# Decoder block on eight cores: packed loads in another order, constants made on chip, new orders of the engines

## Chip, cores and metric

The kernel runs on the eight NeuronCores of one Trainium2 chip, every core with the same program and an eighth of the batch. The time is the device time in microseconds of the slowest core. Lower is better.

## The reference

A pre-norm decoder block in fp32 on x of shape (32, 64, 128), 16 heads of 8 channels, batch 32, sequence 64:

```python
x = x + self_attn(layernorm(x), W_Q, W_K, W_V, W_O)            # interleaved rotary, causal softmax
x = x + cross_attn(layernorm(x), ctx, mask, Wq, bq, ...)       # half-split rotary, ALiBi, mask (1,1,64,64)
x = x + ffn(layernorm(x), W_in, b_in, W_out)                   # 8 binary trees of 255 nodes, depth 7
# ffn: logits = x @ W_in.T + b_in; acts = silu(logits); only the nodes on the path that the
# signs of the logits choose are kept; y = (acts * path) @ W_out.T
```

## The kernel before

A core has 256 rows of x, four batch elements, as T = 2 tiles of 128 rows (two elements each). The six passes are three layers times two tiles; a pass g = 2 * layer + tile has four groups j of four heads in the two attention layers.

*Attention.* DVE takes the statistics of x (`take_stats`, `aggregate`, `add_eps`), POOL raises to the power -0.5 (`invert`), DVE normalises (`norm`, L658). PE turns the tile (`turn_x`, L219, needs the identity in SBUF), ACT copies it to SBUF (`get_xT`, L523). PE projects queries, keys and both again with their rows swapped within a head (`project_self`, L226: four weights, so that the rotary embedding is one product with the cosines plus one with the sines, `rotate_self` L671 and L672, added by `add_k` L677 and `add_q` L681). Each key is masked four times, to one head of a group each (`mask_keys`, on DVE L687 and on ACT L557). `biases` writes a group's mask and position bias into its PSUM bank by a product with a bf16 identity, `scores` (L290) adds the products on top. DVE takes the row maximum (`find_max`, L717) and subtracts it (`shift`, L721), PE turns the result (`turn_scores`, L308, PSUM banks turn0 and turn1 in turn), ACT takes exp (`exps`, L562), and `attend` (L325) multiplies by the values, which carry a column of ones for the sum. `invert_sums` and `normalise` (L729, L733), `turn_o`, `get_oT` and `project_o` follow, then `residual` (L639). The keys and values of the cross layer come from ctx: `cross_keys` (L242), read by ACT (`get_cross_keys`, L541) and rotated, added and masked by POOL (L890, L896, L901); `cross_values` (L252), read by ACT in four copies (`get_cross_values`, L528). The cross layer's queries are `cross_queries` (L343) and `cross_swapped` (L350). `set_mask` (DVE, L693) and `spread_mask` (POOL, L883) turn the input mask into 16 heads of bias.

*FFN.* For each of 16 units (tile, tree) PE makes `logits` (L366, two products of fp32), DVE decides (`decide`, L743), ACT takes silu (L583; the table of silu is loaded once, `load_silu`, L574), PE counts agreeing ancestors (`counts`, L382, for two units), DVE picks (`pick`, L756) and PE adds the unit to the output (`out_product`, L391). `add_y` (L761) ends a tile.

*Order.* Every engine runs one list of calls in the order written; semaphores tie the lists. Nothing is reordered at run time: an instruction that waits holds all behind it on its engine. The lists are at L395 to L515 (PE), L588 to L629 (ACT), L763 to L864 (DVE), L914 to L935 (POOL). SP issues all 19 loads at L179 to L197 on one queue. `keep_clock(n, bank)` (L214) issues n products of ones whose results nobody reads; 12 stand at the start, 5 behind the first scores, and one in four other places. `ident_in`, `w_self_in`, ... are one semaphore for a load each (16 when landed).

## Time and profile before

| | us |
|---|---|
| median of the two timed runs (62.44 and 65.51) | 63.98 |
| profiled execution, its own time | 61.71 |
| its span, slowest core (core 4) | 59.9 |
| its fastest core (core 1) | 56.0 |
| busy on core 4: PE, PE weight loads, DVE, ACT, POOL | 51.6, 38.1, 36.9, 26.1, 12.2 |
| loads | 4.10 MB in 2896 packets, 784 of them under 512 B |

The profile is one execution; times in it count from the start of the span, and between the span and the execution's own time lie 1.8 us of start and end. A timeline row gives start, duration, engine, line of the kernel, operation, output and inputs with shapes, a count if rows were merged, and the idle time before it with what released it. Neighbouring matmuls overlap in their durations, so PE's pace is read from starts. PEclk is the granted TensorE clock: 1.00 is 2.4 GHz, 0.50 is 1.2 GHz. DMA rows give the time from issue to landing.

### The profile page before, as it was taken

The numbers are of one execution on the slowest core, as the hardware profiler recorded it, in microseconds if no ns is written. First come the engines' busy times: TensorE is split into PE (matmuls) and PEld (weight loads), VectorE is DVE, ScalarE is ACT, GpSimd is POOL, SyncE is SP. The second block draws the span as 40 slices with busy tenths as digits, with TensorE's granted clock in tenths as the row PEclk, the third lists the DMA queues.
The fourth block names the chain that finished last, engine by engine and source line by source line (L and its number), as shares of the span: only waits on it lengthen the run. The fifth ranks groups of instructions, "written<-read, shape, count | busy, mean of one in ns | idle before, by whom it ended". The sixth has DMA issues, their size and how long they took to land.

```text
span 59.9 us, 1378 instructions; the slowest of 8 cores (56.0 to 59.9 us)
## 1 busy us (share of the span) xinstructions
PE 51.6 (86%) x464; PEld 38.1 (64%) x467; DVE 36.9 (62%) x119; ACT 26.1 (44%) x81; POOL 12.2 (20%) x28
## 2 busy tenths in 40 slices
...
GB/s 0 49 19 184 263 339 242 130 146 334 278 315 293 55 11 0 5 0 0 11 0 0 5 0 0 0 0 0 11 0 0 0 0 0 0 44 0 0 11 44
DMA packets 2902, 4.18 MB, mean 70 GB/s; under 512 B 784, under 2 KB 2192, under 8 KB 2640
## 3 DMA queue, kind: packets, MB, share of 16 engines
q1 hardware_dynamic: 2896, 4.10, 27.1%
...
## 4 chain that ended last, share of the span: by engine, by line
PE 71%; DMA 11%; DVE 9%; SPq 2%; issue 2%; DVEq 0%
PE stream L391 12%; DMA ident<-in_ident 11%; PE score L366 9%; PE stream L325 8%; PE turn L308 7%; PE score L290 7%; PE turn L226 6%; PE turn L366 4%; PE score L382 2%; PE stream L338 2%; PE stream L219 2%; PE score L268 2%; PE score L263 2%; DVE row_max L717 2%; DVE qkT L681 2%
## 5 line engine op out<-in xcount | busy, mean ns | idle before, releaser
L562 ACT ACTIVATE prob<-turn 128x256 f32<-128x256 f32 x16 | 5.7, 383 | 7.1 <-PE turn L308 7.0
L872 POOL TENSOR_TENSOR rstd<-var_eps,half 128x1 f32<-128x1 f32 x6 | 3.3, 552 | 25.5 <-DVE var_eps L654 25.5
L391 PE MATMUL stream<-w_out,pick_r 128*128 128x128 f32 x64 | 8.3, 275 | 0.0
L583 ACT ACTIVATE act_r<-score,b_in 128x128 f32<-128x128 f32 x22 | 6.9, 367 | 2.4 <-DVE dec_r L743 2.3
L391 PEld LDWEIGHTS stream<-w_out,pick_r 128*128 128x128 f32 x64 | 7.7, 192 | 0.0
L717 DVE TENSOR_REDUCE row_max<-score 128x4 f32<-128x256 f32 x16 | 6.4, 416 | 0.7 <-PE score L290 0.7
L523 ACT COPY xT<-stream 128x128 f32<-128x128 f32 x6 | 1.6, 266 | 12.0 <-PE stream L219 12.0
L366 PE MATMUL score<-xT,w_in 128*128 128x128 f32 x44 | 6.8, 281 | 0.0
L214 PE MATMUL score<-const-bfloat16-1.0 128*128 128x512 bf16 x14 | 6.0, 592 | 0.8 <-PEq L1033 0.8
L308 PE MATMUL turn<-ident,shifted 128*128 128x128 f32 x32 | 5.9, 287 | 0.8 <-DVE shifted L721 0.8
L721 DVE TENSOR_TENSOR shifted<-score,row_max 128x256 f32<-128x256 f32 x16 | 6.4, 418 | 0.1
L646 DVE BATCH_NORM_STATS2 stats<-x 128x6 f32<-128x128 f32 x6 | 1.7, 288 | 6.8 <-DMA x<-in_x 6.7
L366 PEld LDWEIGHTS score<-xT,w_in 128*128 128x128 f32 x44 | 5.7, 191 | 0.2
L308 PEld LDWEIGHTS turn<-ident,shifted 128*128 128x128 f32 x32 | 3.4, 141 | 2.9 <-DVE shifted L721 2.0
L756 DVE SCALAR_TENSOR_TENSOR pick_r<-score,act_r 128x256 f32<-128x256 f32 x12 | 4.9, 415 | 0.4 <-PE score L382 0.3
L743 DVE TENSOR_SCALAR dec_r<-score,b_in 127x128 bf16<-127x128 f32 x11 | 3.8, 349 | 1.4 <-PE score L366 1.0
L219 PE MATMUL stream<-ident,xn 128*128 128x128 f32 x6 | 1.9, 321 | 3.0 <-DMA ident<-in_ident 2.8
L214 PEld LDWEIGHTS score<-const-bfloat16-1.0 128*128 128x128 bf16 x15 | 2.0, 137 | 3.5 <-issue 3.5
L583 ACT ACTIVATE act_r<-turn,b_in 128x128 f32<-128x128 f32 x10 | 3.2, 371 | 1.7 <-DVE dec_r L743 1.6
L658 DVE TENSOR_SCALAR xn<-x,mean_var,rstd 128x128 f32<-128x128 f32 x6 | 2.3, 384 | 2.4 <-POOL rstd L872 2.3
L219 PEld LDWEIGHTS stream<-ident,xn 128*128 128x128 f32 x6 | 0.9, 155 | 4.2 <-issue 3.7
L226 PE MATMUL turn<-xT,w_proj 128*128 128x128 f32 x16 | 3.5, 389 | 0.0
...
## 6 DMA issues: line engine op xcount, KB each, us to landing
...
w_out<-in_w_out SPq DMA_DIRECT2D x1, 1024.0 KB, 11.0
w_proj<-in_w_proj SPq DMA_DIRECT2D x2, 256.0 KB, 5.5
...
x<-in_x SPq DMA_DIRECT2D x2, 64.0 KB, 4.5
...
```

The costliest lines, as they stand in the source:

```text
L214: mm(bank_[:, :], ones[:, 0:P], ones, start=True, stop=True, skip_group_check=True)
L226: last = mm(turn_bank[t][:, n * P:(n + 1) * P], w_proj[:, SELF, n, :], xT[:, t, :], start=True, stop=True)
L290: last = mm(score_bank[j][at, 0:CT], q, k, start=False, stop=True, skip_group_check=True)
L308: last = turn(turn_bank[j % 2][:, m * P:(m + 1) * P], shifted[:, g % T, j, m * P:(m + 1) * P], ident[:, :])
L325: last = mm(product[t][S * b:S * b + S, pair * w:(pair + 1) * w], prob[:, t, j, c:c + S], v[:, 2 * t + b, pair, :, :].rearrange("p a e -> ...
L366: last = mm(logit_bank[n % BANKS][:, u * P:(u + 1) * P], w_in[:, n0:n0 + P], xT[:, t, :], start=True, stop=True)
L391: last = mm(projected[t], pick_r[:, n % RING, u * P:(u + 1) * P], w_out[:, 2 * k + u, :], start=k + u == 0, stop=k == TREES - 1 and u == 1)
L562: activation(prob[:, g % T, j, :], turn_bank[j % 2][:, 0:CT], ACT.Exp).then_inc(exp_done, 1)
L583: last = activation(act_r[:, n % RING, u * P:(u + 1) * P], logit_bank[n % BANKS][:, u * P:(u + 1) * P], ACT.Silu, bias=b_in[:, n % TREES, ...
L717: nc.vector.reduce_max(row_max[:, g % T, j, :], scores_of(j), AX_X).then_inc(max_done, 1)
L721: tt(shifted[:, g % T, j, :].rearrange("p (i k) -> p i k", k=S), scores_of(j), row_max[:, g % T, j, :].unsqueeze(2).to_broadcast([P, GH, S ...
L756: stt(out=halves(pick_r[:, n % RING, :]), in0=got, scalar=0.0, in1=halves(act_r[:, n % RING, :]), op0=ALU.is_equal, op1=ALU.mult).then_inc ...
```

## The change

- SP issues 11 loads instead of 19. `first` (198 KB) holds the self layer's two projection weights, its rotary tables (one copy) and the head mask; `second` (80 KB) its value weight and the causal mask; `third` (404 KB) ctx, the cross weights, tables, biases and the mask; `fourth` the output weights; `tree` the FFN's small constants. Tables of queries and keys are shared; the scale sits in the head mask.
- The fp32 and the bf16 identity are made by two `affine_select` on POOL, ahead of all else there.
- The swapped weights are made on chip: self by two ACT copies (`swap_self`, first in ACT's list), cross by two POOL copies (`swap_cross`).
- `set_mask` leaves DVE; POOL does it in `spread_mask`, which moves behind `add_cross_keys`.
- `get_cross_values` takes a tile at a time, eight copies of 64x64 in the place of four of 64x128, and signals after each tile.
- `project_self` is split in two. All four lists have a new order; fillers: 12 to 11 at the start, 5 to 2 behind the first scores, 1 before scores(2, 0) becomes 2 behind scores(2, 3), the one before scores(3, 3) goes.

The diff, cut to its core:

```diff
+FIRST = 2 * D + 2 * S + GH
+SECOND = D + S // 2
+THIRD = CT + 3 * D + 2 * S + 5 + S // 4
...
         def _(sp):
-sp.dma_start(x[:, 0], io["x"][0:P]).then_inc(x_in[0], 16)
-sp.dma_start(w_proj[:, SELF], io["w_proj"][:, SELF]).then_inc(w_self_in, 16)
-sp.dma_start(x[:, 1], io["x"][P:CT]).then_inc(x_in[1], 16)
-sp.dma_start(ident[:, :], io["ident"]).then_inc(ident_in, 16)
-sp.dma_start(self_mask[:, :], io["self_mask"]).then_inc(causal_in, 16)
-sp.dma_start(rope[:, :], io["rope"]).then_inc(rope_in, 16)
-sp.dma_start(w_v[:, :, :, :], io["w_v"]).then_inc(v_in, 16)
-sp.dma_start(ctxT[:, :], io["ctx"]).then_inc(ctx_in, 16)
-sp.dma_start(w_proj[:, CROSS], io["w_proj"][:, CROSS]).then_inc(cross_in, 16)
-sp.dma_start(b_chan[:, :], io["b_chan"]).then_inc(cross_in, 16)
-sp.dma_start(mask32[S:P, :], io["mask"]).then_inc(mask_in, 16)
-sp.dma_start(w_o[:, :, :], io["w_o"]).then_inc(o_in, 16)
-sp.dma_start(b_o[:, :], io["b_o"]).then_inc(o_in, 16)
+sp.dma_start(x[:, 0, :], io["x"][0:P]).then_inc(x_in[0], 16)
+sp.dma_start(first[:, :], io["first"]).then_inc(first_in, 16)
+sp.dma_start(x[:, 1, :], io["x"][P:CT]).then_inc(x_in[1], 16)
+sp.dma_start(second[:, :], io["second"]).then_inc(second_in, 16)
+sp.dma_start(third[:, :], io["third"]).then_inc(third_in, 16)
+sp.dma_start(fourth[:, :, :], io["fourth"]).then_inc(fourth_in, 16)
 sp.dma_start(cross_bias[:, :], io["cross_bias"]).then_inc(bias_in, 16)
 sp.dma_start(bias_a[0:S, :, :], io["bias_a"]).then_inc(bias_in, 16)
 sp.dma_start(w_in[:, :], io["w_in"]).then_inc(w_in_in, 16)
-sp.dma_start(b_in[:, :, :], io["b_in"]).then_inc(f_in, 16)
-sp.dma_start(ancestor[:, :, :], io["ancestor"]).then_inc(f_in, 16)
+sp.dma_start(tree[:, :], io["tree"]).then_inc(tree_in, 16)
...
 def project_self(t):
-    pe.wait_ge(w_self_in, 16)
+    pe.wait_ge(first_in, 16)
     pe.wait_ge(xT_got[t], SELF + 1)
-    for n in range(4):
-        last = mm(turn_bank[t][:, n * P:(n + 1) * P], w_proj[:, SELF, n, :], xT[:, t, :],
+    for n in range(2):
+        mm(turn_bank[t][:, n * P:(n + 1) * P], w_qk[SELF][:, n, :], xT[:, t, :], start=True, stop=True)
+def project_self_swapped(t):
+    pe.wait_ge(self_swapped, 1)
+    for n in range(2):
+        last = mm(turn_bank[t][:, CT + n * P:CT + (n + 1) * P], w_swap[:, SELF, n, :], xT[:, t, :],
                   start=True, stop=True)
     last.then_inc(qk_ready[t], 1)
 def project_v(t):
-    pe.wait_ge(v_in, 16)
...
 def cross_keys():
-    pe.wait_ge(ctx_in, 16)
-    pe.wait_ge(cross_in, 32)
+    pe.wait_ge(third_in, 16)
+    pe.wait_ge(cross_swapped_w, 1)
     pe.wait_ge(rot_done[0], 1)
-    for n in range(2):
-        last = mm(turn_bank[0][:, n * CT:(n + 1) * CT], w_proj[:, CROSS, 1 + 2 * n, :], ctxT[:, :],
...
 keep_clock(WARM_UP, score_bank[3])
 turn_x(SELF, 0)
 keep_clock(1, score_bank[0])
+project_self(0)
+project_self_swapped(0)
+turn_x(SELF, 1)
+biases(0, 0)
 biases(0, 1)
-biases(0, 0)
+biases(0, 2)
 biases(0, 3)
-biases(0, 2)
-project_self(0)
-turn_x(SELF, 1)
 project_v(0)
 project_self(1)
+project_self_swapped(1)
 cross_keys()
 scores(0, 0)
 scores(0, 1)
 scores(0, 2)
 scores(0, 3)
-keep_clock(AFTER_SCORES, stream_bank[1])
+keep_clock(2, stream_bank[1])
+project_v(1)
 biases(1, 0)
-project_v(1)
+turn_scores(0, 0)
 scores(1, 0)
-turn_scores(0, 0)
 turn_scores(0, 1)
 biases(1, 1)
 scores(1, 1)
+biases(1, 2)
 turn_scores(0, 2)
+attend(0, 0)
 turn_scores(0, 3)
-attend(0, 0)
+biases(1, 3)
 attend(0, 1)
 attend(0, 2)
+turn_scores(1, 0)
 attend(0, 3)
-biases(1, 2)
 scores(1, 2)
-turn_scores(1, 0)
+scores(1, 3)
 turn_o(SELF, 0)
-biases(1, 3)
-scores(1, 3)
-project_o(SELF, 0)
 turn_scores(1, 1)
 attend(1, 0)
+turn_scores(1, 2)
+project_o(SELF, 0)
 biases(2, 2)
-turn_scores(1, 2)
+attend(1, 1)
 turn_scores(1, 3)
-attend(1, 1)
+biases(2, 3)
 attend(1, 2)
+biases(2, 1)
 attend(1, 3)
-biases(2, 1)
+cross_values()
+biases(2, 0)
 turn_x(CROSS, 0)
-biases(2, 3)
-biases(2, 0)
 turn_o(SELF, 1)
 cross_queries(0)
 cross_swapped(0)
 project_o(SELF, 1)
-cross_values()
-keep_clock(1, turn_bank[0])
 scores(2, 0)
 scores(2, 1)
 scores(2, 2)
 scores(2, 3)
+keep_clock(2, turn_bank[0])
 turn_scores(2, 0)
+biases(3, 0)
 turn_x(CROSS, 1)
-biases(3, 0)
-biases(3, 1)
+attend(2, 0)
 turn_scores(2, 1)
 cross_queries(1)
 cross_swapped(1)
-attend(2, 0)
 turn_scores(2, 2)
+biases(3, 2)
 turn_scores(2, 3)
 attend(2, 1)
 biases(3, 3)
+biases(3, 1)
+scores(3, 0)
 attend(2, 2)
 attend(2, 3)
-scores(3, 0)
 scores(3, 1)
+turn_scores(3, 0)
+scores(3, 2)
 turn_o(CROSS, 0)
-biases(3, 2)
-scores(3, 2)
-project_o(CROSS, 0)
-turn_scores(3, 0)
-keep_clock(1, score_bank[0])
 scores(3, 3)
 turn_scores(3, 1)
 attend(3, 0)
+project_o(CROSS, 0)
 turn_scores(3, 2)
 attend(3, 1)
 turn_scores(3, 3)
 attend(3, 2)
+attend(3, 3)
 turn_x(FFN, 0)
 keep_clock(1, score_bank[0])
-attend(3, 3)
+turn_o(CROSS, 1)
 logits(0)
 logits(1)
-turn_o(CROSS, 1)
 logits(2)
+project_o(CROSS, 1)
 counts(0)
 logits(3)
-project_o(CROSS, 1)
 logits(4)
 counts(1)
-logits(5)
 out_product(0)
 out_product(1)
+logits(5)
 logits(6)
...
+def swap_self():
+    act.wait_ge(first_in, 16)
+    for side in range(2):
+        last = copy(pairs_of(w_swap[:, SELF])[:, :, side], pairs_of(w_qk[SELF])[:, :, 1 - side])
+    last.then_inc(self_swapped, 1)
+def pairs_of(w):
+    return w.rearrange("p n (c two) -> p (n c) two", two=2)
...
     act.wait_ge(vc_ready, 1)
-    for a in range(2):
-        for b in range(2):
-            last = get_values(v_cross, a, b, 0, T, turn_bank[1][:, 0:CT])
-    last.then_inc(vc_got, 1)
+    for t in range(T):
+        for a in range(2):
+            for b in range(2):
+                last = get_values(v_cross, a, b, 2 * t, 1, turn_bank[1][:, t * P:(t + 1) * P])
+        last.then_inc(vc_got, 1)
...
+swap_self()
 get_xT(SELF, 0)
 get_xT(SELF, 1)
 get_v(0)
 mask_keys(0)
+get_cross_keys()
 mask_keys(1)
-get_cross_keys()
-get_v(1)
 exps(0, 0)
 exps(0, 1)
+get_v(1)
 exps(0, 2)
 exps(0, 3)
...
 exps(1, 1)
 exps(1, 2)
 exps(1, 3)
+get_cross_values()
 get_xT(CROSS, 0)
 get_oT(SELF, 1)
-get_cross_values()
+exps(2, 0)
 get_xT(CROSS, 1)
-exps(2, 0)
 exps(2, 1)
 exps(2, 2)
 exps(2, 3)
+exps(3, 0)
 get_oT(CROSS, 0)
-exps(3, 0)
 exps(3, 1)
 exps(3, 2)
 exps(3, 3)
+load_silu()
 get_xT(FFN, 0)
-load_silu()
+get_oT(CROSS, 1)
 silu(0)
-get_oT(CROSS, 1)
 silu(1)
 silu(2)
...
+shift(1, 3)
 residual(SELF, 0)
-shift(1, 3)
 take_stats(CROSS, 0)
 aggregate(CROSS, 0)
 add_eps(CROSS, 0)
+invert_sums(SELF, 1)
 norm(CROSS, 0)
-invert_sums(SELF, 1)
 normalise(SELF, 1)
 rotate_queries(0)
 rotate_swapped(0)
+residual(SELF, 1)
 add_queries(0)
-residual(SELF, 1)
 take_stats(CROSS, 1)
 aggregate(CROSS, 1)
+add_eps(CROSS, 1)
 find_max(2, 0)
-add_eps(CROSS, 1)
+norm(CROSS, 1)
 shift(2, 0)
 find_max(2, 1)
-norm(CROSS, 1)
+find_max(2, 2)
 shift(2, 1)
-find_max(2, 2)
 find_max(2, 3)
 shift(2, 2)
+rotate_queries(1)
 shift(2, 3)
-rotate_queries(1)
 rotate_swapped(1)
 add_queries(1)
+find_max(3, 0)
+shift(3, 0)
 invert_sums(CROSS, 0)
 normalise(CROSS, 0)
-find_max(3, 0)
 find_max(3, 1)
-shift(3, 0)
 shift(3, 1)
+find_max(3, 2)
+shift(3, 2)
+find_max(3, 3)
+shift(3, 3)
 residual(CROSS, 0)
-find_max(3, 2)
 take_stats(FFN, 0)
-shift(3, 2)
 aggregate(FFN, 0)
-find_max(3, 3)
 add_eps(FFN, 0)
-shift(3, 3)
+invert_sums(CROSS, 1)
 norm(FFN, 0)
-invert_sums(CROSS, 1)
...
 def spread_mask():
+    pool.wait_ge(third_in, 16)
+    pool.wait_ge(kc_sum, 1)
+    ts(mask_neg[S:P, :], mask8[S:P, :], 1.0, -NEG, ALU.subtract, ALU.mult).then_inc(mask_done, 1)
     pool.wait_ge(mask_done, 1)
     nc.gpsimd.tensor_copy(bias_a[S:P, :, :], mask_neg[S:P, :].unsqueeze(1).to_broadcast([S, H, S])).then_inc(mask_done, 1)
     pool.wait_ge(mask_done, 2)
...
+def swap_cross():
+    pool.wait_ge(third_in, 16)
+    for side in range(2):
+        last = nc.gpsimd.tensor_copy(halves_of(w_swap[:, CROSS])[:, :, side], halves_of(w_qk[CROSS])[:, :, 1 - side])
+    last.then_inc(cross_swapped_w, 1)
+def halves_of(w):
+    return w.rearrange("p n (h a c) -> p (n h) a c", a=2, c=HD // 2)
+for made in (ident, ident16):
+    nc.gpsimd.affine_select(out=made[:, :], in_=nc.const_aps.tensor(1.0, [P, P], F32), pattern=[[-1, P]],
+                            base=0, channel_multiplier=1, compare_op=ALU.is_equal, fill=0.0).then_inc(ident_made, 1)
...
 set_values(v_cross)
-spread_mask()
+swap_cross()
 rotate_cross_keys()
 add_cross_keys()
+spread_mask()
 mask_cross_keys(0)
 mask_cross_keys(1)
```

## Rows read from the trace of the kernel before

**Rows 1.** The list of cores, three of the eight.

```profile
core 2: 56.1 us, clock 1.000
...
core 3: 59.3 us, clock 0.970
...
core 4: 59.9 us, clock 0.972
```

**Rows 2.** Core 4, chain that ended last: start us, us, what.

```profile
2.11 6.65 DMA ident<-in_ident
...
57.43 0.29 DVE x L761
```

**Rows 3.** Core 4, timeline: start us, us, engine, line [idle before <-releaser].

```profile
8.89 0.30 PE L219 MATMUL stream<-ident,xn 128*128 128x128 f32 x1 [2.84 <-DMA ident<-in_ident]
...
11.36 0.42 DVE L671 TENSOR_TENSOR rot_a<-turn,rope 128x256 f32<-128x256 f32 x1 [0.89 <-PE turn L226]
...
16.19 0.41 DVE L717 TENSOR_REDUCE row_max<-score 128x4 f32<-128x256 f32 x1
```

**Rows 4.** Core 2, timeline of the prologue.

```profile
6.32 0.30 PE L219 MATMUL stream<-ident,xn 128*128 128x128 f32 x1 [1.29 <-DMA ident<-in_ident]
...
8.74 0.89 ACT L528 COPY v_self<-stream 64x64 f32<-64x64 f32 x4
...
9.22 0.29 DVE L677 TENSOR_TENSOR qkT<-rot_a,rot_b 128x128 f32<-128x128 f32 x1
...
11.23 1.08 POOL L883 COPY bias_a<-mask_neg 64x1024 bf16<-64x1024 bf16 x1 [2.94 <-DVE mask_neg L693]
...
11.33 1.13 DVE L681 TENSOR_TENSOR qkT<-rot_a,rot_b 128x128 f32<-128x128 f32 x1
...
12.38 0.41 DVE L717 TENSOR_REDUCE row_max<-score 128x4 f32<-128x256 f32 x1
```

**Rows 5.** Core 2, timeline of the last layer.

```profile
36.26 1.28 ACT L574 ACT_TABLE_LOAD   x1
...
36.43 1.16 PE L366 MATMUL score<-xT,w_in 128*128 128x128 f32 x8
...
53.62 0.29 DVE L761 TENSOR_TENSOR x<-stream,x 128x128 f32<-128x128 f32 x1 [0.98 <-PE stream L391]
```

**Rows 6.** Core 4, stretches: length, busy of each engine, PEclk, DMA share, GB/s.

```profile
6.00:8.00 2.00, 0.05 (x1) 0.00 (x0) 0.00 (x0) 0.00 (x0) 0.00 (x0) 1.00 1.00 286
...
10.00:12.00 2.00, 1.98 (x11) 1.72 (x10) 1.11 (x3) 0.29 (x2) 0.69 (x3) 0.53 1.37 158
```

**Rows 7.** Core 2, timeline around the start of the cross layer.

```profile
20.93 1.10 PE L325 MATMUL stream<-v_self,prob 128*64 128x18 f32 x24
...
22.45 0.27 ACT L523 COPY xT<-stream 128x128 f32<-128x128 f32 x1 [0.98 <-PE stream L219]
...
22.87 0.45 PE L343 MATMUL stream<-xT,w_proj 128*128 128x128 f32 x2
...
24.48 1.12 ACT L528 COPY v_cross<-turn 64x128 f32<-64x128 f32 x4 [1.14 <-PE turn L252]
...
24.53 0.83 PE L290 MATMUL score<-kT_cross,q2T 32*64 32x256 f32 x16
...
26.17 0.44 PE L308 MATMUL turn<-ident,shifted 128*128 128x128 f32 x2 [0.81 <-DVE shifted L721]
```

**Rows 8.** Core 4, loads issued at 1.17 and 1.64 us: KB, us to landing.

```profile
w_proj<-in_w_proj SPq DMA_DIRECT2D x1, 256.0 KB, 6.2
...
x<-in_x SPq DMA_DIRECT2D x1, 64.0 KB, 6.9
```

**Rows 9.** Core 2, timeline: POOL's key masks.

```profile
16.02 2.33 POOL L901 TENSOR_TENSOR kT_cross<-k_rot,rope 128x256 f32<-128x256 f32 x4
```

**Rows 10.** Core 2, chain that ended last: score products.

```profile
24.53 0.67 PE score L290 x14
...
31.54 0.58 PE score L290 x4
```

150 lines of the change are left out of this document (75 added, 75 removed).

## The prediction

> **What bounds the kernel now.** I read the list of cores first. All eight run one program on equal amounts of data, and yet the spans go from 56.1 us on core 2 to 59.9 us on core 4 [rows 1]. The time that counts is the slowest core's, so the next question is where core 4 loses 3.8 us. The chain that ended last says: behind the load of the fp32 identity, 6.65 us on core 4 [rows 2]. The timelines say when the difference is complete: the first row maximum of the softmax starts at 16.19 us on core 4 [rows 3] and at 12.38 us on core 2 [rows 4], 3.81 us apart; the last add starts at 57.43 us [rows 2] and at 53.62 us [rows 5], again 3.81 us apart. So everything behind the first maximum takes 41.24 us on both cores, and only the prologue differs. In it two things add up on core 4. The identity lands at 8.76 us (2.11 + 6.65), and PE, which had its warm-up products until about 6.05 us, stood idle for 2.84 us before its first transpose [rows 3]. Then the granted clock fell: 1.00 while PE was idle, 0.53 from 10 to 12 us, so the 1.2 GHz level for nearly all of it [rows 6]. That is the second loss: the identity came 2.6 us later than on core 2, the first maximum 3.8 us later, so the fall cost about 1.2 us (on core 3 by the same reckoning up to 1.7).
>
> Behind the prologue PE is nearly full (the page has it 86% busy), and the order of each engine decides. I mark four points on core 2, whose clock never fell: the first row maximum M0 = 12.38 [rows 4]; the end of the last attention product of the self layer's second tile, M1 = 20.93 + 1.10 = 22.03; the start of the cross layer's first scores M2 = 24.53 [rows 7]; the first logits M3 = 36.43; the last add M4 = 53.62 [rows 5]. The stages are 9.65, 2.50, 11.90 and 17.19 us.
>
> **The change, part by part, on core 4.**
>
> *Identities on chip.* Two affine selects go in front of POOL's program. No row shows one; the bounds are nothing and 1.08 us (POOL's largest single operation, L883 [rows 4]). I take 0.5 each. POOL had 1.4 us to spare before the first inverse root, so up to 0.7 each they cost nothing; at 1.08 the normalised x comes 0.7 us later, still ahead of what gates PE next. The wait of 2.84 us is gone.
>
> *What is late next.* The scalar engine now begins with `swap_self`, which waits for the packed load `first` (198 KB, in the place of 256 KB), and `get_xT(SELF, 0)` is queued behind it. The load that stood there landed at 1.17 + 6.2 = 7.4 us on core 4 [rows 8], and 1.5 us earlier on the fast cores. Bounds for `first`: 5.8 and 7.4 us; I take 7.0, nearest to its own core's row, since it carries three quarters of the bytes. Two swap copies of 128x128 at 0.27 each (as ACT's copy L523 [rows 7]; 0.22 and 0.47 as ends, the latter for the odd stride) and xT at 0.27 give PE its first projection at 7.95 us, 1.4 us sooner than now. Fast cores start at 6.4.
>
> *Second tile of x.* It landed at 1.64 + 6.9 = 8.5 us [rows 8]; behind a smaller load I take 8.0 (7.4 to 8.5). DVE executes in order, and the norm of tile 1 stands before `rotate_self(0)`: from landing to the norm's end is 1.75 us, so the rotation starts at 9.75 against 11.36 [rows 3], a gain of 1.6. From there at the full clock DVE has 1.7 us of rotations, adds and masks of tile 0 (to 11.45) and 1.3 of tile 1 (to 12.75). Beside it PE runs the second projection and the cross keys (behind `swap_cross`, below) to 12.3, and ACT, behind project_v(0) at 10.7, get_v (0.89 [rows 4]) and mask_keys(0) (0.70) to 12.35. The scores start at 12.4, and 0.7 us later, as now behind M2, comes the first maximum: 13.1. The removed `set_mask` and `spread_mask` matter here: now `add_q` of tile 1 takes 1.13 us (an add of this shape, L677, takes 0.29 [rows 4]) while POOL spreads the mask for 1.08 us [rows 4], and it stands just before the first maximum. I add 0.1 for `swap_cross` (below), so M0 = 13.2. That is 3.0 us sooner than 16.19 on core 4, and on a fast core (M0 11.0 to 11.4) 1.0 to 1.4.
>
> *swap_cross* is two POOL copies of 128x128 in short runs. Nearest are POOL's 128x256 products at 0.58 each (2.33 for four [rows 9]); I take 0.5 each, ends 0.45 and 1.08. They run beside the self keys of tile 0 on DVE. The row of `add_q` shows what that can do: it ended only when the POOL copy had. The Trainium skill ("SBUF — State Buffer", Who interferes with whom) says that VectorE with two SBUF inputs and GpSimd reading SBUF take one port pair in turn, for whole instructions. By that rule the adds and masks would wait for one copy, 0.5 us more in the sum; by the rows alone I count 0.1, since ACT's masks end later than DVE's anyway. The spread itself goes to a time when DVE reads PSUM, where a maximum takes its 0.41 us beside POOL's work as without it: nothing.
>
> *M0 to M1.* Bias products and transposes are interleaved otherwise; three cross biases more fall into the stage (+0.4), scores(1, 2) and (1, 3) stand side by side (-0.5: the cross layer's first score products, issued side by side, took 0.67 us for all, four alone 0.58 [rows 10]), project_v(1) lies before the first shift (-0.3), and scores(1, 0) waits for ACT, which now takes the cross keys (0.84) ahead of `mask_keys(1)` (+0.4), the fillers fall from five to two in time that waits anyway. Sum 9.65 - 0.15 = 9.5 (9.2 to 10.2).
>
> *M1 to M2.* This is where I expect the loss. Now: after M1 PE turns x, ACT copies it at 22.45 (0.27), the queries start at 22.87; `cross_values` follows and its four copies (1.12 us from 24.48) lie beside the scores [rows 7]. After: `get_cross_values` stands before `get_xT(CROSS, 0)` on ACT, and it is eight copies of 64x64 instead of four of 64x128. They wait for PE's four products, which come after M1: ACT starts at M1 + 0.7. Four copies of that size took 0.89 us [rows 4], so eight take 1.77 and end at M1 + 2.45; the copy of xT follows, and the queries start 0.42 after its start (22.87 - 22.45), at M1 + 2.9, where now it is M1 + 0.84. PE has only 0.6 us of work in these 2.9. From queries to scores it is 1.66 us now, plus 0.1 as residual(SELF, 1) stands before add_queries. M2 = M1 + 4.65, 2.15 us more. The ends: 2.9 (were the copies free) and 5.0. The Trainium skill ("ScalarE: Activation LUTs", What ACT_TABLE_LOAD costs) gives an immediate-scale activate 186 ns plus 0.833 ns per column, and 93 ns overlap of neighbours. By it eight copies would be an estimated 1.26 us, the sum 0.5 less; the four that ran show 0.22 each.
>
> *M2 to M3.* norm(CROSS, 1) now stands before shift(2, 0) and waits for POOL's root: +0.45 for the first transpose of the stage, which came at M2 + 1.64 [rows 7]. Later turn_o(CROSS, 0) no longer stalls (-0.6), one filler goes (-0.2), scores(3, 0) and (3, 1) are parted (+0.3 to 0.5). The last attention product ends at M2 + 11.85, as now. But then: project_o(CROSS, 0) comes after attend(3, 0), and its residual after shift(3, 3), so norm(FFN, 0) is done 0.65 us behind the last product (now 1.2 before it); and ACT loads the silu table (1.28 us [rows 5]) plus its first use (0.2) before `get_xT(FFN, 0)`, where now it comes behind it. exps(3, 3) ends at M2 + 11.5, the table at 13.0, xT at 13.3, logits at 13.4: +1.5 (0.9 to 1.8).
>
> *M3 to M4.* PE-bound. One transpose leaves the stage: 17.1.
>
> The packed later loads (third, fourth, tree) land before their users in any case. SP issues 11 loads instead of 19, and each issue is 0.4 us of SP, not of a waiting engine.
>
> **Sum.** 13.2 + 9.5 + 4.65 + 13.4 + 17.1 = 57.85 against 57.43. The span has 2.47 us behind that point (59.9 - 57.43), so 60.3; the profiled execution's own time is 1.81 above its span: 62.1 us against 61.71, +0.7%. The two timed runs lie 0.7 and 3.8 above the profiled one; with the smaller of the two distances the forecast is 62.9 us, 1.7% under their median of 63.98, which I read as the same time, for their median has 1.5 us of spread to either side. A difference of 2% is about what can be told here.
>
> **The rivals.** *One, the clock falls in the middle (slower).* After the change PE idles between M1 + 1.2 and M1 + 2.9, then again before the scores and before the first transpose, with 0.6 us and 1.1 us of work between. On core 4 an idle of 2.84 us was followed by the 1.2 GHz level [rows 3, 6]; on core 2 an idle of 1.29 us [rows 4] was not, as its clock of 1.000 shows [rows 1]. The new gap lies between them, and it decides: if the clock falls behind it, some 1.2 to 1.7 us are added at dense fp32 work, on every core: span 61.8, 63.6 us by its own profile, 64.4 by the runs. The Trainium skill ("TensorE: Matmul & The Clock Gate", What's actually happening) says that the default state is throttled and activity releases it; by this rule the idle stretch brings the lower level, as it did on core 4 (1.00, then 0.53). Chance 0.25. *Two, the clock falls in the prologue as now.* PE idles from 5.8 to 7.95 on the slow cores, 2.1 us with one transpose before it; priced by core 4, +1.2: 63.3, by the runs 64.1. Chance 0.15. *Three, the front gains more than I allow (faster).* The pause in the early loads shrinks with fewer and larger packets: `first` at 5.8 and x at 7.0 on the slow cores too, so M0 at 12.2, and ACT's copies at 0.15 each: 60.3 - 1.0 - 0.5 = 58.8, 60.6 us by its profile, 61.3 by the runs. For it: 784 packets under 512 B on the page; against: core 2 had the same packets and landed 1.5 us sooner. Chance 0.22. *Mine*: 0.38.
>
> **Numbers.** Faster by over 2% is rival three, 0.22; within 2% is my case, 0.38; slower by over 2% are rivals one and two, 0.40. Range 60.4 to 66.0: at the low end rival three by its own profile, at the high end rival one with the spread of the runs above it.
>
> **What would show it.** PE's wait for the identity gone and ACT's first copy started by `first`; M0 near 13 on the slowest core and 11 on a fast one; spans closer together over the cores; a wait of PE of about 2 us before the cross queries, with eight copies of some 0.22 us before the copy of xT; the table load between exps(3, 3) and the copy of xT. Wrong it would be if ACT took the copies in under 1 us, if the queries started within 1.5 us of M1, if M0 on the slowest core lay above 15 or under 12, or if the granted clock fell behind M0.

## The result and the profile after

The kernel after takes 67.59 us (median of 11 runs, 66.52 to 67.96); the kernel before, timed beside it, 63.41 us (10 runs, 61.26 to 65.51). The medians stand as 1.066 to 1; from the undisturbed runs alone, which are few (three of after's), the ratio is 1.098 with a 95% interval of 1.086 to 1.109. Every run of after is above every run of before: slower, and outside the forecast range of 60.4 to 66.0. The profiled execution of after took 67.37 us.

The list of cores of after, which answers to [rows 1]:

```profile
core 2: 61.3 us, clock 0.944
...
core 7: 65.7 us, clock 0.844
```

Before, three cores in the profile had a mean clock near 0.97 and the others 1.00. Now the best has 0.944 and the slowest 0.844. The page says the same by slices of the span:

```profile
span 65.7 us, 1381 instructions; the slowest of 8 cores (61.3 to 65.7 us)
PE 58.6 (89%) x463; PEld 43.1 (66%) x463; DVE 36.0 (55%) x118; ACT 27.8 (42%) x87; POOL 13.6 (21%) x33
PEclk9999999999999975555569855555599999999999
first<-in_first SPq DMA_DIRECT2D x1, 194.0 KB, 4.0
```

A slice is 1.64 us. Two troughs of 5 stand in the middle, and none at the front. PE is busier than before, 89%, and yet slower: a product counts as busy for longer at 1.2 GHz (the first scores of the cross layer, below, for 1.48 us where they took 0.83). That is why the busy share alone does not show the loss. `first` landed 4.0 us after its issue at 1.24; `w_proj` had taken 6.2 [rows 8].

The timeline of core 7 of after, from the identities to the last add, which answers to [rows 3 to 5] and [rows 7]:

```profile
0.90 0.54 POOL L932 TENSOR_SCALAR_AFFINE_SELECT ident<-const-float32-1.0 128x128 f32<-128x128 f32 x2 [0.39 <-POOLq L1058]
...
5.27 0.51 ACT L528 COPY w_swap<-first 128x128 f32<-128x128 f32 x2 [3.19 <-DMA first<-in_first]
5.49 0.42 PE L216 MATMUL stream<-ident,xn 128*128 128x128 f32 x1
...
11.03 0.43 DVE L723 TENSOR_REDUCE row_max<-score 128x4 f32<-128x256 f32 x1 [0.20 <-PE score L291]
...
21.69 1.78 ACT L537 COPY v_cross<-turn 64x64 f32<-64x64 f32 x8 [1.44 <-PE turn L252]
...
23.50 0.27 ACT L522 COPY xT<-stream 128x128 f32<-128x128 f32 x1
...
23.90 0.76 PE L344 MATMUL stream<-xT,third 128*128 128x128 f32 x2 [1.89 <-ACT xT L522]
...
26.10 1.48 PE L291 MATMUL score<-kT_cross,q2T 32*64 32x256 f32 x16 [0.58 <-DVE q2T L716]
...
41.71 1.28 ACT L584 ACT_TABLE_LOAD   x1
...
43.89 2.02 PE L367 MATMUL score<-xT,w_in 128*128 128x128 f32 x8
...
63.38 0.29 DVE L767 TENSOR_TENSOR x<-stream,x 128x128 f32<-128x128 f32 x1 [0.98 <-PE stream L392]
```

The front does what the change says: both identities in 0.54 us, both swap copies in 0.51, the first transpose right behind the warm-up, and the first row maximum at 11.03 where core 4 of before had 16.19 [rows 3]. Then eight copies of `v_cross` stand ahead of the copy of xT, and PE waits 1.89 us for it. The same first scores that took 0.83 us [rows 7] now show 1.48. The chain of core 7 has the copies one by one. On core 2 of before the chain stayed on PE in this place, and reached the queries 1.0 us behind the last attention product, which it left at 22.03 (first fence after, second before):

```profile
20.95 0.66 PE turn L252 x4
...
21.69 0.21 ACT v_cross L537
...
23.50 0.27 ACT xT L522
```

```profile
22.03 0.21 PE score L268
...
23.03 0.29 PE stream L343 x2
```

The stretches of core 7 (length; busy of PE, PEld, DVE, ACT, POOL; PEclk; DMA share; GB/s) show both falls; they answer to [rows 6]:

```profile
10.00:12.00 2.00, 1.96 (x23) 1.12 (x21) 1.73 (x6) 1.90 (x7) 0.74 (x2) 1.00 0.91 296
...
22.00:24.00 2.00, 0.11 (x2) 0.13 (x1) 0.00 (x0) 1.82 (x9) 0.02 (x1) 0.94 0.02 4
24.00:26.00 2.00, 1.52 (x6) 1.23 (x6) 1.14 (x5) 0.00 (x0) 0.00 (x0) 0.50 0.00 0
...
34.00:36.00 2.00, 2.00 (x28) 1.13 (x26) 1.16 (x4) 0.00 (x0) 0.00 (x0) 1.00 0.00 0
36.00:38.00 2.00, 2.00 (x13) 0.82 (x12) 1.87 (x6) 0.75 (x2) 0.00 (x0) 0.85 0.00 0
```

PE does 0.11 us of work between 22 and 24, and the clock is at 0.50 behind it. It comes back at 34.0, stays for 3.4 us, and falls again at 37.4, where PE's column is full. Ahead of this second fall no row shows a gap.

The stages between the prediction's marks, from the timelines of each core (full clock: a core whose granted clock was 1.00 in that stage):

| us | before | after, full clock | after, core 7 | forecast |
|---|---|---|---|---|
| M0 | 12.4 to 16.2 | 11.0 to 11.7 | 11.03 | 13.2 |
| M0 to M1 | 9.65 | 9.92 to 10.03 | 9.92 | 9.5 |
| M1 to M2 | 2.50 | 4.51 | 5.15 | 4.65 |
| M2 to M3 | 11.90 | 13.76 (e2, core 2) | 17.79 | 13.4 |
| M3 to M4 | 17.19 | 17.87 | 19.49 | 17.1 |

With the second column core 7 would end at 11.03 + 9.92 + 4.51 + 13.76 + 17.87 = 57.09, and it ended at 63.38. So 6.3 us of it came with the lower clock: 0.6, 4.0 and 1.6 in the last three stages. The other cores fell as well: all eight between 23.7 and 27.3, for 6.8 us or, on core 7, 10.2 us, and all but core 2 once more between 35.8 and 38.5, again for 6.8 or 10.2 us. Core 2, which had the first fall alone until its last add, took 47.35 us from M0 to M4 where the second column gives 46.06: its first fall cost 1.3 us.

### The profile page after: what moved, and what is told of

It is laid out like the page before. It is cut to its first block, busy times and chain, and to the rows that moved or that the text cites. A ratio compares the mean times of both kernels' runs of the same rounds, so it can differ in the third digit from the quotient of the medians.

```text
span 65.7 us, 1381 instructions; the slowest of 8 cores (61.3 to 65.7 us)
## 1 busy us (share of the span) xinstructions
PE 58.6 (89%) x463; PEld 43.1 (66%) x463; DVE 36.0 (55%) x118; ACT 27.8 (42%) x87; POOL 13.6 (21%) x33
## 3 DMA queue, kind: packets, MB, share of 16 engines
q1 hardware_dynamic: 1808, 3.61, 19.3%
## 4 chain that ended last, share of the span: by engine, by line
PE 88%; ACT 3%; DVE 3%; issue 2%; ACTq 0%
PE stream L392 11%; PE stream L326 10%; PE turn L309 10%; PE score L291 9%; PE score L367 9%; PE score L211 9%; PE turn L367 4%; PE stream L339 3%; ACT v_cross L537 3%; PE score L383 3%; PE score L269 2%; PE turn L223 2%; PE stream L344 2%; PE stream L216 2%; PE score L264 2%
## 5 line engine op out<-in xcount | busy, mean ns | idle before, releaser
L593 ACT ACTIVATE act_r<-score,tree 128x128 f32<-128x128 f32 x22 | 6.8, 366 | 4.1 <-DVE dec_r L749 4.0
L309 PE MATMUL turn<-ident,shifted 128*128 128x128 f32 x32 | 8.4, 354 | 0.0
L367 PEld LDWEIGHTS score<-xT,w_in 128*128 128x128 f32 x44 | 6.7, 223 | 0.5 <-issue 0.3
L749 DVE TENSOR_SCALAR dec_r<-score,tree 127x128 bf16<-127x128 f32 x11 | 3.8, 348 | 3.6 <-PE score L367 3.6
L326 PEld LDWEIGHTS stream<-v_cross,prob 128*64 128x64 f32 x64 | 3.7, 197 | 2.1 <-issue 2.0
L291 PE MATMUL score<-kT_cross,q2T 32*64 32x256 f32 x32 | 4.2, 532 | 0.6 <-DVE q2T L716 0.6
L593 ACT ACTIVATE act_r<-turn,tree 128x128 f32<-128x128 f32 x10 | 3.1, 363 | 3.1 <-DVE dec_r L749 3.0
L326 PE MATMUL stream<-v_cross,prob 128*64 128x18 f32 x64 | 4.4, 260 | 0.0
L367 PE MATMUL turn<-xT,w_in 128*128 128x128 f32 x20 | 3.6, 307 | 0.0
L749 DVE TENSOR_SCALAR dec_r<-turn,tree 127x128 bf16<-127x128 f32 x5 | 1.8, 351 | 2.9 <-PE turn L367 2.9
## 6 DMA issues: line engine op xcount, KB each, us to landing
w_out<-in_w_out SPq DMA_DIRECT2D x1, 1024.0 KB, 10.9
```

The source lines that it names most:

```text
L291: last = mm(score_bank[j][at, 0:CT], q, k, start=False, stop=True, skip_group_check=True)
L309: last = turn(turn_bank[j % 2][:, m * P:(m + 1) * P], shifted[:, g % T, j, m * P:(m + 1) * P], ident[:, :])
L326: last = mm(product[t][S * b:S * b + S, pair * w:(pair + 1) * w], prob[:, t, j, c:c + S], v[:, 2 * t + b, pair, :, :].rearrange("p a e -> ...
L367: last = mm(logit_bank[n % BANKS][:, u * P:(u + 1) * P], w_in[:, n0:n0 + P], xT[:, t, :], start=True, stop=True)
L593: last = activation(act_r[:, n % RING, u * P:(u + 1) * P], logit_bank[n % BANKS][:, u * P:(u + 1) * P], ACT.Silu, bias=b_in[:, n % TREES, ...
L749: ts(dec_r[0:INNER, n % RING, :], logit_bank[n % BANKS][0:INNER, 0:P], b_in[0:INNER, n % TREES, 0:1], 0.0, ALU.add, ALU.is_gt).then_inc(de ...
```

## The experiments

The first four ask which part costs what, and whether the clock's falls hang on gaps that can be removed.

**e1, the cross values behind xT on ACT** (nothing else of after's lists touched):

```diff
 exps(1, 3)
-get_cross_values()
 get_xT(CROSS, 0)
 get_oT(SELF, 1)
+get_cross_values()
```

> The changed kernel with one move on ACT: the eight copies of get_cross_values stand behind get_xT(CROSS, 0) and get_oT(SELF, 1) again, as before the change. Theory (the copies ahead of xT open a gap of 2 us on PE, and the gap is what lets the clock fall): the cross queries start about 1.0 us behind M1 instead of 2.95, M2 near M1 + 2.7, no 1.2 GHz between 24 and 33 us; the time falls by 2.1 us of gap and 2 to 5 us of clock, to 61 to 63 us. Rival (the thinner PE list as a whole, fewer fillers and parted scores, lets the clock fall): only the 2 us go, the 1.2 GHz stretches stay, 65 us.

64.78 us (median of 5, 63.65 to 65.05), near the rival's 65 and above the theory's 61 to 63. Beside it before had 64.82 in the median of 7; one of these took 250.11, and without it the median is 63.60. The queries start 1.37 us behind M1 in the place of 2.95, and M1 to M2 is 2.93. No core's clock falls there any more. But it falls on all eight at 31.9 to 34.6 and comes back at 42.6 to 45.7, so M2 to M3 is 15.1 to 16.8. The stage got back 1.6 us, where 2.1 was expected; the second fall has a cause of its own. The stretches of core 3 of e1:

```profile
30.00:32.00 2.00, 2.00 (x28) 1.03 (x27) 1.43 (x5) 0.00 (x0) 0.00 (x0) 1.00 0.00 0
32.00:34.00 2.00, 2.00 (x10) 0.60 (x10) 1.45 (x4) 0.75 (x2) 0.00 (x0) 0.60 0.00 0
```

PE is busy for all of 30 to 32, and the clock falls at the end of it. What it does there is in PE's timeline of core 3 of e1:

```profile
29.81 0.65 PE L291 MATMUL score<-kT_cross,q2T 32*64 32x256 f32 x4
30.39 0.65 PE L326 MATMUL stream<-v_cross,prob 128*64 128x18 f32 x16
30.96 0.65 PE L291 MATMUL score<-kT_cross,q2T 32*64 32x256 f32 x4
31.54 0.44 PE L309 MATMUL turn<-ident,shifted 128*128 128x128 f32 x2
31.91 0.68 PE L291 MATMUL score<-kT_cross,q2T 32*64 32x256 f32 x4
```

Score products, which use 32 of the 128 rows of the array, and attention products of 18 columns fill the stretch; only one pair of them is of 128 rows by 128 columns.

**e2, the gap filled instead of removed** (after, with products of ones where PE waits):

```diff
 turn_o(SELF, 1)
+keep_clock(8, turn_bank[0])
 cross_queries(0)
...
 project_o(SELF, 1)
+keep_clock(3, turn_bank[0])
 scores(2, 0)
```

> The changed kernel with the wait left in and filled: 8 products of ones ahead of cross_queries(0) and 3 ahead of scores(2, 0). Theory: the gap of 2 us stays (queries at M1 + 2.9), but the clock stays at 2.4 GHz through the first half of the cross layer; that saves 2.5 to 5 us, 62.5 to 65 us. If the fall depends on something later as well, the second stretch at 1.2 GHz, from 37 us, remains and shows on some cores. Rival (the clock's fall is a matter of the list behind M2): the granted clock still falls before 30 us, 67 us.

66.12 us (median of 6, 65.36 to 66.69), above the 62.5 to 65 of the theory. The wait of the queries is as long as in after (2.95), M1 to M2 is 4.51 or 4.52 on all cores, and the first fall is gone. The second stays (33.9 to 36.4 on seven cores). So the first fall follows from the idle, not from the copies. Core 2 fell only at 40, behind M3, and gives M2 to M3 of this list at the full clock, 13.76. Its timeline just ahead of M3:

```profile
36.80 0.29 DVE L652 TENSOR_TENSOR x<-stream,x 128x128 f32<-128x128 f32 x1 [0.24 <-PE stream L339]
...
37.90 0.55 POOL L879 TENSOR_TENSOR rstd<-var_eps,half 128x1 f32<-128x1 f32 x1 [9.58 <-DVE var_eps L667]
...
38.25 0.41 PE L326 MATMUL stream<-v_cross,prob 128*64 128x18 f32 x8 [0.22 <-ACT prob L574]
38.70 0.26 DVE L737 RECIPROCAL inv_sum<-stream 128x16 f32<-128x16 f32 x1 [0.89 <-PE stream L326]
38.88 0.25 DVE L671 TENSOR_SCALAR xn<-x,mean_var,rstd 128x128 f32<-128x128 f32 x1
...
39.19 0.33 PE L216 MATMUL stream<-ident,xn 128*128 128x128 f32 x1 [0.52 <-DVE xn L671]
```

The norm of the FFN's first tile waits on DVE behind `invert_sums(CROSS, 1)`, which waits for the last attention product of the pass; the list before has the norm ahead of it. That is not all of the delay: POOL's inverse root is ready only at 38.45 (37.90 + 0.55), so without `invert_sums` the norm could start 0.43 us sooner. The root follows the residual at 36.80, which waits for `project_o(CROSS, 0)`, moved behind attend(3, 0) in this list. The first logits follow at 39.92.

**e3, the moved values alone, in the kernel before:**

```diff
 attend(1, 3)
+cross_values()
 biases(2, 1)
...
 project_o(SELF, 1)
-cross_values()
 keep_clock(1, turn_bank[0])
...
 exps(1, 3)
+get_cross_values()
 get_xT(CROSS, 0)
 get_oT(SELF, 1)
-get_cross_values()
```

> The kernel before with this part of the change alone: cross_values right behind attend(1, 3) on PE and get_cross_values (still four copies, 1.12 us) ahead of get_xT(CROSS, 0) on ACT. Theory: the queries start at M1 + 2.2 instead of + 0.84, so +1.3 us directly, and the clock falls on at least some cores, as the gap is about 1.2 to 1.5 us long and a second one follows before the scores: 64.5 to 68 us against 63.4, slower by 2 to 6%. Rival (the order behind M2 is what matters): +1.3 us and clock 1.00 behind M0.

70.7 us (median of 5; 63.34 to 71.09), against 64.82 (63.60) for before and 64.5 to 68 expected. M1 to M2 grows by 1.27 us, to 3.77, as the queries start 2.28 behind M1. The rest is the clock: in the profiled execution cores 0 and 3 fall once behind M0, for 3.4 us and 1.4 us of loss, and core 7 stays low from 29.6 to 50.1 and loses 8.3. The list of cores and the stretches of core 7 in the profiled execution (68.22 us):

```profile
core 1: 57.3 us, clock 1.000
...
core 7: 66.4 us, clock 0.846
```

```profile
28.00:30.00 2.00, 1.49 (x10) 1.08 (x11) 2.00 (x7) 0.55 (x2) 0.97 (x2) 0.90 0.00 0
30.00:32.00 2.00, 2.00 (x15) 1.73 (x15) 1.52 (x5) 0.38 (x1) 0.00 (x0) 0.50 0.00 0
48.00:50.00 2.00, 2.00 (x11) 2.00 (x10) 1.44 (x5) 0.91 (x5) 0.00 (x0) 0.50 0.04 8
```

Same program, same data sizes, 9.1 us between two cores. The slowest of eight decides, so a fall that hits one or two cores in most runs costs the median nearly all of it.

**e4, the front alone:** after's loads, identities, swap copies and prologue, and behind the first scores PE's, ACT's and DVE's lists of before (with the eight copies in the old place).

```diff
 get_xT(CROSS, 0)
 get_oT(SELF, 1)
+get_cross_values()
 get_xT(CROSS, 1)
...
 project_o(SELF, 1)
+cross_values()
+keep_clock(1, turn_bank[0])
 scores(2, 0)
...
```

> The new front alone: packed loads, identities and swapped weights made on chip, mask spread later, first tile in front, eight value copies; the lists of PE, ACT and DVE behind the first scores are those of the kernel before, fillers included. Theory: M0 at 11 to 11.7 us on all cores (16.2 on the slowest before), M0 to the last add 41.2 us as before plus 0.6 for the eight copies if they show: span 54.5 to 56, time 56.5 to 58 us, faster by 8 to 10%. Rival (the new front itself, late cross keys or POOL work, costs behind M0): M1 or M2 later, 59 us or more.

57.20 us in the median, as the theory had it; three runs at 57.09 to 57.23, and one, the profiled, at 61.23, in which core 5 alone fell from 31.8 to 42.0:

```profile
30.00:32.00 2.00, 1.90 (x19) 1.06 (x12) 1.80 (x7) 0.37 (x1) 0.00 (x0) 0.94 0.00 0
32.00:34.00 2.00, 2.00 (x9) 0.62 (x7) 1.33 (x6) 0.38 (x1) 0.00 (x0) 0.50 0.00 0
```

That is 7.9 us behind its M2, in the stage in which after has its second fall (7.8 to 10.2 us behind M2 in e1), and it cost this core 4.2 us. So the old lists lose the clock there too, on one core of eight here; the new ones do on seven or eight. On the other cores M0 is 10.9 to 12.3, M1 to M2 2.50, M2 to M3 11.89, M3 to M4 17.19. The front is worth 7.6 us against the runs of before beside it, 6.4 without the one at 250.11 (and 5.6 in e8, below, against others). That is more than the prologue's 3.8. One run of before beside it has a core of 65.3 us at a mean clock of 0.827, which is some 22 us at the lower level (an estimate, 2 x 0.173 x 65.3), longer than a prologue: this core lost the clock behind M0 too. Here three of four runs have 0.997 or more on all cores. Why the new front makes such falls rarer is not shown.

**e5, the score products put side by side** (e1, with scores(3, 0) behind attend(2, 3)):

```diff
-scores(3, 0)
 attend(2, 2)
 attend(2, 3)
+scores(3, 0)
 scores(3, 1)
```

> e1 (value copies behind xT) with scores(3, 0) and scores(3, 1) side by side again, behind attend(2, 3); nothing else of PE's list moves. In e1 the clock fell at 31.5 to 34.5 us on all eight cores, behind a stretch from 28.5 us in which PE's rows show no idle but are attention products and score products of 32 of 128 rows, one group at a time. Theory (a PE full by its rows, with little in the array, is enough to lose the clock; the parted scores are that stretch): four products run beside four others, 0.5 us less, and the fall disappears on some or most cores: 60 to 63 us. Rival (the fall comes from the idle of 0.4 to 0.65 us around the first transposes of the cross layer, 24 to 27 us): the falls stay as in e1, at most 0.5 us better, 64 us.

64.83 us (median of 4, 64.66 to 65.35); the clock falls on all cores at 31.5 to 33.6, as in e1. That the parting of the two caused the fall was wrong.

**e6, four products of ones into that stretch** (e1 and):

```diff
 scores(3, 0)
+keep_clock(1, stream_bank[1])
 attend(2, 2)
 attend(2, 3)
+keep_clock(1, stream_bank[1])
 scores(3, 1)
+keep_clock(1, stream_bank[1])
 turn_scores(3, 0)
 scores(3, 2)
+keep_clock(1, stream_bank[1])
 turn_o(CROSS, 0)
```

> e1 with four single products of ones (0.22 us each at 2.4 GHz) put between the score and attention products from scores(3, 0) to scores(3, 2); they compute nothing that is read. Theory (thin array work in a full stretch loses the clock): they cost 0.9 us of PE and keep the 2.4 GHz level on most cores, which is worth 4 to 5 us: 60 to 62 us. Rival (idle earlier, at 24 to 27 us, is what counts): 0.5 to 0.9 us slower than e1, 65 us.

62.32 us (median of 11, 61.76 to 62.79), 2.5 us under e1, and 1.9 to 2.5 under e5 and e7, which ran beside it and have no such products. More work for PE, in a stretch that was full, made the kernel faster. M2 to M3 is 14.75 to 14.93: 13.76 and four products of about 0.25. The stretches of core 1 of e6:

```profile
30.00:32.00 2.00, 2.00 (x25) 1.08 (x24) 1.49 (x5) 0.00 (x0) 0.00 (x0) 1.00 0.00 0
32.00:34.00 2.00, 2.00 (x14) 0.77 (x13) 1.60 (x4) 0.75 (x2) 0.00 (x0) 1.00 0.00 0
...
38.00:40.00 2.00, 2.00 (x10) 1.75 (x9) 0.35 (x1) 0.55 (x2) 0.00 (x0) 0.50 0.00 0
```

PE's busy time at 30 and 32 is that of e1's core 3; the clock is not. A later fall appears on six cores at 37.6 to 39.0, for 3.4 us, at the waits ahead of M3; the two cores without it have 17.87 from M3 to M4, the six 18.8 to 19.3.

**e7, the silu table behind the copy of xT,** in e1, and **e9,** in e6:

```diff
 exps(3, 3)
-load_silu()
 get_xT(FFN, 0)
+load_silu()
 get_oT(CROSS, 1)
```

> e1 with get_xT(FFN, 0) ahead of load_silu() again. The table load (1.28 us) and its first use (0.2) stood between exps(3, 3) and the copy of xT. Theory: M3 comes 0.5 to 0.9 us earlier; the stretch at 1.2 GHz from 32 us stays, since it begins before this place, but may end one step sooner: 63 to 64.3 us. If the hole ahead of M3 is itself what holds the clock down to 44 us, some cores return to 2.4 GHz before 40 us and the time is 61 to 62.

> e6 (value copies behind xT, four products of ones among the scores) with get_xT(FFN, 0) ahead of load_silu() as well. In e6 the first fall behind M0 was gone, but six of eight cores fell at 37.5 to 39 us, at the hole ahead of M3 in which ACT loads the silu table ahead of xT. Theory (each thin stretch costs its own fall, and this hole is the last one): no core falls behind M0, M2 to M3 is 14.0 to 14.5 us and M3 to M4 17.9 on all cores: 59.5 to 60.5 us against 62.3. Rival (the fall at 37.5 us comes from the whole list): it stays, 61.5 us or more.

e7 took 64.20 us (median of 4, 64.16 to 65.42), its falls as in e1 on seven cores; on core 5, which kept its clock to M3, M2 to M3 is 13.75, the same as in e2 with the table in front. e9 took 62.26 us (4 runs, 62.22 to 62.60), where 59.5 to 60.5 was expected; M2 to M3 is 14.75 again, and the fall at 38 comes on three cores instead of six. So the table does not set M3, against my forecast. The timeline of core 0 of e9 shows what does:

```profile
37.37 0.26 DVE L673 TENSOR_SCALAR xn<-x,mean_var,rstd 128x128 f32<-128x128 f32 x1
...
37.68 0.33 PE L216 MATMUL stream<-ident,xn 128*128 128x128 f32 x1 [0.52 <-DVE xn L673]
...
38.04 0.27 ACT L526 COPY xT<-stream 128x128 f32<-128x128 f32 x1 [1.45 <-PE stream L216]
38.33 1.28 ACT L588 ACT_TABLE_LOAD   x1
```

ACT stands idle for 1.45 us and the copy still waits for the transpose of xn. The table, moved behind it, delays the first silu instead: M3 to M4 is 18.27 on the cores that kept the clock, 0.4 more.

**e8, the front with five products of ones** (e4 and):

```diff
 scores(2, 3)
+keep_clock(3, turn_bank[0])
 turn_scores(2, 0)
...
 scores(3, 1)
+keep_clock(2, stream_bank[1])
 turn_o(CROSS, 0)
```

> e4 (new front, lists of before behind M0) with 3 products of ones in PE's wait ahead of turn_scores(2, 0) and 2 ahead of turn_o(CROSS, 0), where PE idles 0.8 and 0.65 us. Theory: they lie in idle time, so an undisturbed core keeps M0 to M4 at 41.3 to 41.9 us; and the single core of e4 that fell to 1.2 GHz at 31.5 us has no successor: 57.0 to 57.5 us in nearly all runs, where e4 had 57.1 and once 61.2. Rival (fillers there are in the way): 0.3 to 0.6 us slower than e4's fast runs.

57.39 us (median of 6, 57.14 to 57.51). Before beside it had 62.94 in the median of 17, and its fastest run, 59.60, is slower than each of the six. No core falls between the first row maximum and the last add, spans are 55.0 to 55.7, and M2 to M3 pays 0.23 for the fillers. This version and e4 beat both kernels. Whether its fillers keep away the fall that one of e4's four runs had is not settled by six runs without one. Its slowest core:

```profile
core 7: 55.7 us, clock 1.000
```

**e10, four copies of 64x128 in the early place** (after, one loop of `get_cross_values` taken back):

```diff
-for t in range(T):
-    for a in range(2):
-        for b in range(2):
-            last = get_values(v_cross, a, b, 2 * t, 1, turn_bank[1][:, t * P:(t + 1) * P])
-    last.then_inc(vc_got, 1)
+for a in range(2):
+    for b in range(2):
+        last = get_values(v_cross, a, b, 0, T, turn_bank[1][:, 0:CT])
+last.then_inc(vc_got, 2)
```

> The changed kernel with get_cross_values as four copies of 64x128 and one signal, still ahead of get_xT(CROSS, 0). Theory: four copies take 1.12 us instead of 1.78, so the queries start at M1 + 2.3 instead of 2.95 and M2 at M1 + 3.85; the gap of 1.2 us and more, in an order that is thin elsewhere, still loses the clock, on most cores, so 64.5 to 67 us. If the split into eight had been the cause of the fall, the granted clock stays 1.00 before 32 us and the time is 63 to 65.

66.05 us in the median of 5 (64.23 to 72.37, so the median alone is used). The copies take 1.12 us, the queries start at M1 + 2.28 and M1 to M2 is 3.84: of the 2.0 us that this stage lost, 0.67 is the split into eight. PE's wait is 1.23 us (core 0), and the first fall now hits two cores of eight (3 and 5), not most of them as expected; the second hits all.

**e11, the fp32 identity loaded** behind the second tile of x, in e8 (the bf16 one still made on POOL):

```diff
 sp.dma_start(x[:, 1, :], io["x"][P:CT]).then_inc(x_in[1], 16)
+sp.dma_start(ident[:, :], io["ident"]).then_inc(ident_in, 16)
...
-pe.wait_ge(ident_made, 1)
+pe.wait_ge(ident_in, 16)
```

> e8 with the fp32 identity loaded from memory (64 KB, fourth on SP's queue, behind the second tile of x), where e8 makes it on POOL; all loads behind it come one place later. Theory: the identity is the load that PE waited for before the change, but now ACT's swap copies wait for `first`, which lands 1 us ahead of it: the first transpose moves from 5.5 to 6.0 to 7.5 us, M0 by 0.5 to 1.5 us, the rest is equal: 58 to 59 us. Rival (M0 is set by x of tile 1 and by ACT, the identity is hidden): 57.4 to 57.7 us.

57.72 us in the median of 4 (57.29, 57.37, 58.07 and 60.37) against 57.39, which is the rival's case. The first transpose comes at 5.4 to 6.2 in the place of 4.8 to 5.5, and M0 spreads from 10.8 to 12.4 (10.9 to 11.8 in e8, but 10.9 to 12.3 in e4, which makes its identity on chip too). So the fp32 identity on chip is worth 0.3 us in the median, with few runs on either side, and the rest of the front carries the gain: the loads' new order and size, the swapped weights, the moved mask. Which of these does was not tried. The run at 60.37 has no lost clock (1.00 on all cores, 58.6 us on core 4), and what made it slow is not known.

**e12, e3 with its gap filled:**

```diff
 turn_o(SELF, 1)
+keep_clock(5, turn_bank[0])
 cross_queries(0)
...
-keep_clock(1, turn_bank[0])
+keep_clock(4, turn_bank[0])
 scores(2, 0)
```

> e3 (the kernel before with the value products and copies ahead of xT) with the wait filled: 5 products of ones ahead of cross_queries(0), and 4 instead of 1 ahead of the cross layer's scores. Theory: e3 lost 1.3 us by the wait itself and the rest, up to 8 us, by the clock; filled, M1 to M2 stays at 3.77 us, the clock behind M0 stays at 2.4 GHz on all cores: 1.3 us over the kernel before, 64 to 66 us by its spread, never 70. Rival (something else in e3 lengthened core 7's run): 70 us again in some runs.

62.48 us (61.65 to 63.25, 4 runs) against 70.7 for e3, below the 64 to 66 expected. M1 to M2 is 3.99, longer by 0.22 than e3's. One core of the profiled eight (5) falls behind M0, at 33.6: 7.9 us behind its M2, at the place of e4's core 5 and not at e3's (2.6 to 2.9 us behind M2). Eight more products that nobody reads gave 8 us back. Before beside it has 64.18, although M0 to M4 is 42.7 here and 41.24 in before's profile. The slowest cores of these seven runs of before have mean clocks of 0.89 to 0.94, lower than the 0.97 that the prologue's fall alone leaves, which fits falls behind M0 that the fillers keep away; only the profiled run has a trace to show it.

## Why the prediction was wrong

*What bounds before, and the front.* For the profiled execution the reading held: the prologue's wait and its fall of the clock made the slow core slow, and both went. But that was an execution in which no core fell behind M0. Other runs of before have cores at 63 to 65 us with a clock of 0.83 to 0.89, and at 0.827 the fall in the middle was there already (e4). The timed run at 65.51 us was a hint of it. The front's term was mis-sized: M0 13.2 on the slowest core, measured 11.0 to 11.7. I had `first` land at 7.0; it landed at 5.2 (1.24 + 4.0), sooner than rival three's 5.8. The swap copies took 0.26 each where 0.27 was taken, the selects 0.27 where 0.5 was. One step was wrong here: the packed later loads were said to land before their users in any case, and `third` does not. On core 5 of after, whose M0 is the latest (11.74), PE waits for it ahead of the cross keys, which stand before the first scores:

```profile
10.01 0.67 PE L244 MATMUL turn<-third 128*128 128x256 f32 x2 [0.77 <-DMA third<-in_third]
```

*swap_cross beside DVE.* On core 7 the two adds took 0.29 and 0.28. On core 1, where the copies ran beside them, the timeline has:

```profile
8.42 0.59 POOL L925 COPY w_swap<-third 128x128 f32<-128x128 f32 x2 [0.28 <-DMA third<-in_third]
8.51 0.35 DVE L688 TENSOR_TENSOR qkT<-rot_a,rot_b 128x128 f32<-128x128 f32 x1
8.78 0.37 DVE L692 TENSOR_TENSOR qkT<-rot_a,rot_b 128x128 f32<-128x128 f32 x1
```

That is 0.15 us more for both, near the 0.1 that was counted. The Trainium skill ("SBUF — State Buffer", Who interferes with whom) calls the port pair that the two share an exclusive lock, by which 0.5 had been worked out; the rows show that the two do get in each other's way, and less.

*M0 to M1.* 9.5 forecast, 9.92 to 10.03 measured. e4 has 9.79 to 10.05 with the old lists behind the first scores, so most of the excess over 9.65 came with the front; which wait makes it was not tried.

*M1 to M2.* Right in place, mechanism and size: eight copies in 1.78 us, queries at M1 + 2.95 (forecast 2.9), 4.51 where the clock held (forecast 4.65). The estimate of 1.26 us for the copies, worked out from the figures of the Trainium skill ("ScalarE: Activation LUTs", What ACT_TABLE_LOAD costs), was too low; from one copy to the next it stayed 0.22.

*M2 to M3.* The size was near (13.4 against 13.76), the reason was wrong. I made the silu table the last wait; e7 and e9 show that moving it leaves M3 where it was. The norm came last, which I had seen and taken for the lesser: 0.43 us of its delay is the wait behind `invert_sums`, the rest comes with the later residual (e2).

*M3 to M4.* 17.1 forecast, 17.87 measured; the order in the FFN was taken as free and cost 0.7 against before.

*The step that failed: the clock stays up behind M0.* My case put the loss by the clock behind M0 at nothing; it was 6.3 us on the slowest core. Without the falls core 7's marks sum to 57.1, at the forecast's 57.85 less 0.8. That nearness is in part luck: M0 came 2.2 us sooner than forecast, and the stages behind it took 1.4 us more. The case "the clock falls in the middle" was rival one, with 0.25, priced at 1.2 to 1.7 us for one fall. That fall happened on every core, and where it came alone (core 2) it cost 1.3 us, as priced. A second fall came on seven of eight. Two errors lie in the price of the slowest core. First, the length: in before's prologue a fall lasted 3.4 us; behind M0 those of after lasted 6.8 or 10.2 us each, on core 7 twice 10.2. The rate was about the same: for each us at the lower level a core lost 0.2 to 0.4 us, in the prologue (1.2 us of 3.4) and behind it (1.3 of 6.8 on core 2 of after, 4.2 of 10.2 on core 5 of e4, 8.3 of 20.5 on core 7 of e3). What sets the length is open. Second, I looked for gaps alone. The second fall has none ahead of it: e1 keeps it without the first, e6 has it no more with four products of ones. It is the larger one: on e1's cores, which have it alone, M0 to M4 is 3 to 4.8 us above the sum at the full clock (9.92 + 2.93 + 13.76 + 17.87 = 44.48). My own list of what would refute me (the granted clock falling behind M0, M0 under 12) was met at both points.

*How far the cause is shown.* That the wait ahead of the cross queries brings the first fall is shown both ways: removed (e1) or filled (e2) it goes, made in the kernel before (e3) it comes on three cores of the profiled eight, filled there (e12) it goes again on all eight. The Trainium skill's rule ("TensorE: Matmul & The Clock Gate", What's actually happening), that the throttled state is the default and activity releases it, agrees with these. By that rule alone a PE with 2.00 of 2.00 us busy would have kept its clock, and here the measurement decides. That the second fall belongs to the stretch of score and attention products is shown as far as this: products of ones placed there keep it away (e6), and moving the silu table (e7) or pairing the scores (e5) does not. The old lists have the same fall in the same stage (e4, e12), but on one core of eight, so the new order made a rare fall a regular one. What in the order decides is open: that thin products count for less than their busy time was only argued, and the shorter waits at 24 to 27 us were never filled by themselves. Open too is why one core falls and its neighbour does not.

*The account.* From e8 (57.39) to after (67.59) are 10.2 us for the new lists, and for e8's five fillers, which after does not have. On core 7, from M0 on, after takes 52.35 and e8 41.61, 10.74 more: 4.5 at the full clock (2.0 in M1 to M2, 1.6 in M2 to M3, 0.7 in the FFN, 0.1 in M0 to M1) and 6.3 by the clock. An earlier M0 gives 0.7 back.
